# The last 128 batches of a product network as two units of 64, with four feature groups over the partitions

### What is the reference?

```python
emb = tables[jnp.arange(26)[None, :], inputs]          # 2048 x 26 x 64, fp32
flat = emb.reshape(2048, 26 * 64)
lz = flat @ lin_w + lin_b                              # 2048 x 256
delta = jnp.einsum('bfe,of->boe', emb, inner_w)        # 256 x 26 weights
lp = jnp.sqrt(jnp.sum(delta * delta, axis=-1))         # 2048 x 256
h = jax.nn.relu(jnp.concatenate([lz, lp], 1) @ w1 + b1)
out = jax.nn.sigmoid(h @ w2 + b2)                      # 2048 x 1
```

### What does the change do?

Fifteen tiles stay as they are. The last 128 batches become two units of 64 (indices 15 and 16), of which each is gathered with four feature groups (of 7, 7, 6 and 6 features) by 32 batches over the partitions, and two batch halves of 32 in the free dimension. A unit has seven chunks, in blocks of 2, 2, 2 and 1, so 14 gathers, the last two of 64 rows. It runs two steps of pair products in place of four, and its sums, square root and hidden layer span 64 columns in place of 128. Copies of a block out of PSUM are two instructions where both feature-group pairs are there. The first transposes of the last unit stand ahead of the finish of the one before it. The indices of the small units come with four more loads and three more VectorE instructions.

The diff, cut to its core:

```diff
+    SB = 32
+    SMALL_BLOCKS = [range(0, 2), range(2, 4), range(4, 6), range(6, 7)]
+    SHORT_C = 6
+    START = (0, 7, 14, 20)
+    FULL = TILES - 1
+    FINAL = FULL + 1
+    FIRST_STEP = [u * STEPS for u in range(FULL + 1)] + [FULL * STEPS + SB // STEP_B]
+    def is_small(u):
+        return u >= FULL
+    def blocks(u):
+        return SMALL_BLOCKS if is_small(u) else BLOCKS
+    def half(u):
+        return SB if is_small(u) else HB
+    def rows_in(u, c):
+        return P // 2 if is_small(u) and c == SHORT_C else P
+    def landed(u, k):
+        return sum(16 * 2 * len(blocks(v)[k]) for v in range(u % BUF, u + 1, BUF))
...
+    small_dram = r_inputs.rearrange("(g b t) f -> b t g f", b=SB, t=TILES)
...
+            for fq in range(4):
+                n = SHORT_C + 1 if fq < 2 else SHORT_C
+                sp.dma_start(small_raw[fq * SB:(fq + 1) * SB, :, 0:n],
+                             small_dram[:, FULL, :, START[fq]:START[fq] + n]).then_inc(small_idx_loaded, 16)
...
-            for t in range(TILES):
-                s = t % BUF
-                if t < 2:
-                    pool.wait_ge(rows_ready, t + 1)
-                if t >= BUF:
-                    pool.wait_ge(tile_turned, (t - BUF + 1) * NB)
-                for k, chunks in enumerate(BLOCKS):
+            for u in range(FINAL + 1):
+                s = u % BUF
+                if u < 2:
+                    pool.wait_ge(rows_ready, u + 1)
+                if u == FULL:
+                    pool.wait_ge(rows_ready, 3)
+                if u >= BUF:
+                    pool.wait_ge(tile_turned, (u - BUF + 1) * NB)
+                for k, chunks in enumerate(blocks(u)):
                     for c in chunks:
+                        n = rows_in(u, c)
                         for h in range(2):
+                            idx = (small_row[0:n, (u - FULL) * 2 + h, c:c + 1] if is_small(u)
+                                   else idx_row[:, u, h, c:c + 1])
                             nc.gpsimd.indirect_dma_start(
-                                emb[s][:, c, h, :], None, table_rows,
-                                bass.IndirectOffsetOnAxis(ap=idx_row[:, t, h, c:c + 1], axis=0)
-                            ).then_inc(gathered[s][k], 16)
+                                emb[s][0:n, c, h, :], None, table_rows,
+                                bass.IndirectOffsetOnAxis(ap=idx, axis=0)).then_inc(gathered[s][k], 16)
...
+            def turn(u, k):
+                s, n = u % BUF, u * NB + k
+                pe.wait_ge(gathered[s][k], landed(u, k))
                 if n >= 1:
                     pe.wait_ge(xt_kept[(k - 1) % 2], (n - 1) // 2 + 1)
+                for i, c in enumerate(blocks(u)[k]):
+                    rows = rows_in(u, c)
+                    last = nc.tensor.transpose(turned[:, i * P:i * P + rows],
+                                               emb[s][0:rows, c, :, :].rearrange("p h e -> p (h e)"),
+                                               ident[0:rows, 0:rows])
                 last.then_inc(tile_turned, 1)
...
+            def linear(u, k):
+                s, hb = u % BUF, half(u)
+                if is_small(u):
+                    features = [start + c for c in blocks(u)[k] for start in START[0:rows_in(u, c) // SB]]
+                else:
+                    features = [fh * FH + c for c in blocks(u)[k] for fh in range(2)]
+                for f in features:
                     for h in range(2):
                         rows = slice(h * E, (h + 1) * E)
+                        nc.tensor.matmul(head[h][0:HID, 0:hb], fold[rows, f, :], xt[s][rows, 0:hb, f],
                                          start=(f == 0), stop=False)
 
+            def products(u):
+                s = u % BUF
+                turn(u, 1)
+                linear(u, 0)
+                turn(u, 2)
+                linear(u, 1)
+                turn(u, 3)
+                pe.wait_ge(xt_kept[1], (u + 1) * NB // 2)
+                for step in range(half(u) // STEP_B):
+                    n = FIRST_STEP[u] + step
                     if n >= GRAMS:
                         pe.wait_ge(pairs_kept[0], n - GRAMS + 1)
                         pe.wait_ge(pairs_kept[1], n - GRAMS + 1)
...
                                                     xt[s][rows, b0:b0 + QUAD, 0:F],
                                                     start=True, stop=True)
                     last.then_inc(gram_done, 1)
+                linear(u, 2)
+                linear(u, 3)
+
+            def finish(u):
+                s, hb, t = u % BUF, half(u), min(u, FULL)
+                kept = FIRST_STEP[u] + hb // STEP_B
+                pe.wait_ge(pairs_kept[0], kept)
+                pe.wait_ge(pairs_kept[1], kept)
                 for oh in range(OH):
                     for q in range(Q):
+                        last = nc.tensor.matmul(sums[:, oh * P:oh * P + 2 * hb], ww[:, q, oh, :],
+                                                pairs[s][:, q, 0:2 * hb], start=(q == 0), stop=(q == Q - 1))
                 last.then_inc(square_done, 1)
+                pe.wait_ge(lp_ready, u + 1)
                 for oh in range(OH):
                     for h in range(2):
+                        last = nc.tensor.matmul(head[h][0:HID, 0:hb], w1_sb[:, OH + oh, :],
+                                                lp[:, oh, h * hb:(h + 1) * hb],
                                                 start=False, stop=(oh == OH - 1))
                 last.then_inc(hid_done, 1)
+                pe.wait_ge(hid_ready, u + 1)
+                first = (u - t) * 2 * SB
+                nc.tensor.matmul(sums[first:first + 2 * hb, y_col + t:y_col + t + 1], hid[:, 0:2 * hb], w2_sb[:, :],
                                  start=True, stop=True).then_inc(y_done, 1)
...
+            turn(0, 0)
+            for u in range(FINAL):
+                products(u)
+                if u == FULL:
+                    turn(u + 1, 0)
+                finish(u)
+                if u != FULL:
+                    turn(u + 1, 0)
+            products(FINAL)
+            finish(FINAL)
+        def keep_turned(copy, u, k):
+            s, chunks = u % BUF, blocks(u)[k]
+            c0, n = chunks[0], len(chunks)
+            if not is_small(u):
+                dst = xt[s][:, :, 0:F].rearrange("p b (v c) -> p c v b", v=2)
+                return copy(dst[:, c0:c0 + n, :, :], turned[:, 0:n * P].rearrange("p (c v b) -> p c v b", v=2, b=HB))
+            dst = xt[s][:, 0:SB, 0:START[2]].rearrange("p b (v c) -> p c v b", v=2)
+            if c0 == SHORT_C:
+                return copy(dst[:, c0, :, :], turned[:, 0:2 * SB].rearrange("p (v b) -> p v b", v=2))
+            src = turned[:, 0:n * P].rearrange("p (c w v b) -> p w c v b", w=2, v=2, b=SB)
+            copy(dst[:, c0:c0 + n, :, :], src[:, 0, :, :, :])
+            dst = xt[s][:, 0:SB, START[2]:F].rearrange("p b (v c) -> p c v b", v=2)
+            return copy(dst[:, c0:c0 + n, :, :], src[:, 1, :, :, :])
...
+            def turned_block(u, k):
+                act.wait_ge(tile_turned, u * NB + k + 1)
+                keep_turned(nc.scalar.copy, u, k).then_inc(xt_kept[0], 1)
+
+            turned_block(0, 0)
+            for u in range(FINAL + 1):
+                hb = half(u)
+                turned_block(u, 2)
+                if u >= BUF:
+                    act.wait_ge(square_done, u - BUF + 1)
+                for step in range(hb // STEP_B):
+                    act.wait_ge(gram_done, FIRST_STEP[u] + step + 1)
+                    keep_pairs(nc.scalar.copy, u, step, range(0, 2)).then_inc(pairs_kept[0], 1)
+                if u == FULL:
+                    turned_block(u + 1, 0)
+                act.wait_ge(square_kept, u + 1)
+                if u > 0:
+                    act.wait_ge(hid_done, u)
+                nc.scalar.activation(lp[:, :, 0:2 * hb], square[:, :, 0:2 * hb], ACT.Sqrt).then_inc(lp_ready, 1)
+                if u not in (FULL, FINAL):
+                    turned_block(u + 1, 0)
+            act.wait_ge(y_done, FINAL + 1)
             nc.scalar.activation(y_sig[:, :], sums[:, y_col:y_col + TILES], ACT.Sigmoid).then_inc(sig_ready, 1)
...
+            dve.wait_ge(feat_ready, 6)
+            dve.wait_ge(small_idx_loaded, 4 * 16)
+            rows_of(small_raw[:, :, :], small_no[:, :, :], small_lim[:, :, :], small_feat[:, :, :], small_row[:, :, :], 2)
```

More of the change, by code:

```diff
@@ L69, in bank @@
             return ctx.enter_context(nc.psum_tensor(name, [P, BANK], fp32))
[L71 to L74, removed]
+        idx_raw = sb("idx_raw", [P, FULL, 2, FH], i32)
+        idx_lim = sb("idx_lim", [P, FULL, 2, FH])
+        idx_feat = sb("idx_feat", [P, FULL, 2, FH])
+        idx_row = sb("idx_row", [P, FULL, 2, FH], u32)
         feat_no = sb("feat_no", [P, 2 * FH], i32)
+        small_raw = sb("small_raw", [P, 4, SHORT_C + 1], i32)
+        small_lim = sb("small_lim", [P, 4, SHORT_C + 1])
+        small_feat = sb("small_feat", [P, 4, SHORT_C + 1])
```

(110 more changed lines are left out.)

### What does the profiler show before the change?

How to read it: one execution, slowest core, us unless ns; L and a number is a source line. 1 busy time by engine, 2 the same in 40 slices (tenths; PEclk the granted TensorE clock), 3 DMA queues, 4 the chain that set the end, 5 groups by cost and what they waited for, 6 DMA issues and landing times.

```text
span 545.6 us, 9205 instructions
## 1 busy us (share of the span) xinstructions
PE 354.0 (65%) x3654; PEld 308.2 (56%) x3654; DVE 178.6 (33%) x630; ACT 171.3 (31%) x580; POOL 393.7 (72%) x424
## 2 busy tenths in 40 slices
PE   1898787764946748375674738746494664837567
PEld 0597666653835637365573727636384563826456
DVE  4601616250614205161231515224061430616124
ACT  1301625251515215061340515224051420506134
POOL 6777777777777777777777777777777777777720
PEclk9999889895587856787576775778557775657757
DMA  7221222122122222222222221212212122122200
GB/s 163 26 28 26 29 28 28 28 28 28 28 26 28 28 28 26 27 28 28 26 28 28 28 26 27 28 27 28 27 28 26 28 28 26 28 28 28 28 12 2
DMA packets 20156, 16.26 MB, mean 30 GB/s; under 512 B 11794, under 2 KB 13458, under 8 KB 20114
## 3 DMA queue, kind: packets, MB, share of 16 engines
q0 software_dynamic: 13312, 13.66, 19.5%
q1 hardware_dynamic: 6144, 1.95, 1.6%
q10 hardware_dynamic: 658, 0.07, 0.1%
HBM read 15.64 MB, written 0.01 MB: 29 GB/s over the span
## 4 chain that ended last, share of the span: by engine, by line
POOL 58%; issue 19%; PE 14%; DVE 4%; SPq 2%; ACT 1%; DMA 1%; POOLq 0%; DVEq 0%
POOL emb L183 58%; PE head L225 4%; PE head L245 3%; DVE pairs L310 3%; PE sums L283 2%; PE gram L271 2%; PE turned L236 2%; SPq L157 1%; PE gram L218 1%; DMA idx_raw<-in_r_inputs_dram 1%; ACT xt L300 1%; DMA emb<-in_L_rec_tables_dram,idx_row 0%; PE gram L201 0%; PE head L289 0%; DVE linT L319 0%
## 5 line engine op out<-in xcount | busy, mean ns | idle before, releaser
L183 POOL DMA_INDIRECT emb<-in_L_rec_tables_dram,idx_row x416 | 392.7, 944 | 128.7 <-issue 126.2
L310 ACT COPY pairs<-gram 26x56 f32<-26x56 f32 (+1 forms) x512 | 122.7, 240 | 62.1 <-PE gram L271 55.3
L310 DVE COPY pairs<-gram 26x56 f32<-26x56 f32 (+1 forms) x512 | 127.8, 250 | 35.4 <-PE gram L271 27.2
L236 PE MATMUL turned<-ident,emb 128*128 128x128 f32 x208 | 51.4, 378 | 110.9 <-DMA emb<-in_L_rec_tables_dram,idx_row 94.6
L271 PE MATMUL gram<-xt 64*128 64x104 f32 x1024 | 95.8, 349 | 34.3 <-DVE pairs L310 26.4
L271 PEld LDWEIGHTS gram<-xt 64*128 64x128 f32 x1024 | 86.3, 252 | 44.3 <-ACT pairs L310 32.6
L245 PE MATMUL head<-xt,fold 64*32 64x64 f32 x1664 | 100.9, 286 | 0.0
L236 PEld LDWEIGHTS turned<-ident,emb 128*128 128x128 f32 x208 | 31.3, 184 | 121.4 <-DMA emb<-in_L_rec_tables_dram,idx_row 111.1
L245 PEld LDWEIGHTS head<-xt,fold 64*32 64x32 f32 x1664 | 89.0, 142 | 12.7 <-issue 12.3
L300 ACT COPY xt<-turned 128x512 f32<-128x512 f32 x32 | 32.6, 1020 | 192.3 <-PE turned L236 192.3
L300 DVE COPY xt<-turned 128x512 f32<-128x512 f32 (+1 forms) x32 | 22.2, 694 | 210.6 <-PE turned L236 210.6
(11 more groups left out here) (36 smaller groups left out, 45.4 us busy)
## 6 DMA issues: line engine op xcount, KB each, us to landing
emb<-in_L_rec_tables_dram,idx_row POOLq DMA_INDIRECT x416, 2.7
lin_sb<-in_L_rec_lin_w_dram SPq DMA_DIRECT2D x1, 1664.0 KB, 8.6
idx_raw<-in_r_inputs_dram SPq DMA_DIRECT2D x4, 48.8 KB, 7.1
w_sb<-in_L_rec_w_dram ACTq DMA_DIRECT2D x1, 64.0 KB
inner_sb<-in_L_rec_inner_w_dram SPq DMA_DIRECT2D x1, 26.0 KB, 2.5
idx_raw<-in_r_inputs_dram SPq DMA_DIRECT2D x1, 6.5 KB, 2.2
idx_raw<-in_r_inputs_dram ACTq DMA_DIRECT2D x1, 6.5 KB, 2.5
lin_b_sb<-in_L_rec_lin_b_dram ACTq DMA_DIRECT2D x1, 1.0 KB
```

The costliest lines, as they stand in the source:

```text
L183: nc.gpsimd.indirect_dma_start(emb[s][:, c, h, :], None, table_rows, bass.IndirectOffsetOnAxis(ap=idx_row[:, t, h, c:c + 1], axis=0)).then ...
L236: last = nc.tensor.transpose(turned[:, i * P:(i + 1) * P], emb[s][:, c, :, :].rearrange("p h e -> p (h e)"), ident[:, :])
L310: last = copy(dst[:, :, first:first + STEP_B - j:QUAD, :], src[j * SLOTS:j * SLOTS + F, :, :, j, l * Q:l * Q + nf])
```

### How fast was the old version?

| what | before |
|---|---|
| median of 3 runs | 547.72 us (547.6 to 548.42) |
| profiled execution, its own time | 547.41 us |
| its span | 545.6 us |
| busy share GpSimd, TensorE, VectorE, ScalarE | 72%, 65%, 33%, 31% |
| mean granted TensorE clock, share of full speed | 0.74 |
| granted clock from 505 to 510 us, from 515 to 537.4 us, from 537.4 to 541 us | 1.00, 0.50, 0.94 |
| chain that ended last, by engine | GpSimd 58%, issue 19%, TensorE 14%, VectorE 4% |

### Did it help?

Slower: a run takes 1.0% more time than it did.

The kernel with the two small units took 553.65 us in the median (551.97 to 554.75, 4 runs), the kernel before 547.84 us beside it: a ratio of 1.0102 (95% interval 1.0081 to 1.0124), so it is slower by about 1%. The profiled execution took 553.12 us with a span of 551.0 us, 5.4 us longer than the span before.

A forecast was written before the change was run, and what follows sets the result against it. The prediction took TensorE's chain, no longer the gathers, to set the end. Products starting 5.7 us later against 6.3 us gained behind them gave -0.6 us: 547.1 us, range 545.0 to 549.6.

The forecast's parts named there:

- gathers no longer set the end: End of the kernel: the last of 28 gathers is issued at about 524.9 us, and TensorE's chain ends later.
- the predicted end: End of the second small unit: its products start at about 532.2 us, with 12.8 us from there to the end.
- this finish: First small unit, sums to output column on TensorE: sums from 521.9 to 524.9 us, head to 527.1.
- estimate 3: Sums of a small unit: about 3 us, set beside 3.36 us measured for 128 columns.
- The rival: Small units at half clock, or copies and sums at full cost: about 1.5 us each, 550 us; slower had chance 0.18.
- The rival's other arm: Small units' two-part copies and 64-column sums cost as much as full ones: about 1.5 us each; slower had chance 0.18.
- the 6.3 us of gain: Last unit, pair products to end: 12.8 us instead of 19.1, from two pair steps in place of four and shorter sums.
- A term that was overpriced: Linear multiplications of a small unit: weight loads do not halve, so 61 ns each, as 32 took 1.96 us.

### Why was the prediction wrong?

**What was right: gathers no longer set the end.** The prediction said that two more gathers come at no cost, since TensorE's chain ends later than they do. That held: the last gather was issued at 524.71 us, and TensorE turned its rows at 534.05 without a wait.

**The main cause: the sums cost each unit as much as a whole tile, and ran mostly at the half clock.** Each unit multiplies the same 14 weight blocks as a whole tile (the trace shows two records for each, 28 in all), in front of 64 columns in place of 128. The two sets took 6.21 and 5.37 us where the prediction counted 3 for each: 5.6 of the 6.0 us by which the span, 551.0, passed the predicted end, 545.0. The first unit's finish, from its sums to its output column, so held TensorE from 522.4 to 530.8 us, 8.4 us in which the rest of the second unit's transposes could not run; the prediction had counted this finish too, with 5.2 us.

Two runs divide the loss. With both finishes kept and the sums widened to 128 columns, the kernel took 548.83 us, 0.3% above the kernel before (1.0034, interval 1.0021 to 1.0047). With both units kept but one finish behind the second, it took 545.72 us, 7 to 8 us less than the change as made (553.65) and some 1.8 less than the kernel before (547.47 beside it, 0.9971, interval 0.9951 to 0.999). So the narrow units, their two-part copies and the gathers cost nothing on balance; the second finish costs the whole loss and more, and more than half of that goes with the narrow sums.

**The step that failed: "estimate 3" for the sums.** The prediction gave each set about 3 us, from 3.36 us for 128 columns at the full clock in tile 14, and expected 64 columns to be somewhat cheaper. Two things were wrong in it. The smaller one, 0.3 us for each set, is the width, which saves next to nothing: at the full clock 28 multiplications of 64 columns took 3.31 us and 28 of 128 took 3.36. The Trainium skill, "TensorE: Matmul & The Clock Gate", section "LDWEIGHTS (loading the stationary operand)", says that a weight load's time goes by the columns of the weights, and those stayed at 128; the trace agrees: at the full clock the 28 weight loads took 3.19 us in front of 64 columns and 3.18 us in front of 128. The larger one, 2.9 and 2.1 us, is the clock, which was a full one in the estimate: the small units ran at 0.50 through the first sums, and it fell from 0.96 to 0.50 in the second.

**The clock, in numbers.** With 128 columns in the small units' sums and nothing else changed, the kernel took 548.83 us in place of 553.65: 4.8 us less for twice the columns, or 3.7 by the ratios of both to the kernel before (1.0034 and 1.0102). At one clock the wider sums are no cheaper (3.36 against 3.31 us), so the gain points to the clock: in the profile the second unit's pair products ran at 1.00, not 0.50. By what way the wider sums bring that about is not shown. The width of a set does not decide its clock alone: the first wide set took 3.36 us at a clock that was already 1.00 before it began, the second lost the clock in mid-run (4.99 us), and in the kernel before, with its last sums split into two sets of 64 columns, all 56 multiplications ran at 1.00 (6.43 us). The Trainium skill, same page, section "What's actually happening", says that the engine's clock is held back by default and that activity releases it. By busy time alone the trace does not agree: TensorE was busy for 6.19 of 6.20 us in the change's first sums and was granted 0.50, and in the second sums the clock fell while it was busy. With linear multiplications of 64 columns in place of 32 the first unit's sums ran at 1.00, the second's did not, and the kernel took 551.8 us (1.0105), no clear gain. Which activity the clock follows is not settled here.

**The rival had the right mechanism and too small a price.** The prediction named the half clock as the way to the slower side, with about 1.5 us for each unit. Against the 3.3 us of the full clock it cost 2.9 and 2.1 us in the sums, and about 1 us in each unit's pair steps, which went from products to sums in 6.5 us where 5.5 were counted: the first copy starts 2.2 us behind the first product at the half clock, and 1.25 at the full one (with the wider sums, where the second unit's products ran at 1.00, these steps took 5.6 us). The rival's other arm, that 64-column sums cost as much as full ones, held too, for 0.3 us a set.

The rows before already had the slower price. In the last tile before, whose products started at 526.50 us at a clock of 0.50, VectorE's first copy came 2.15 us later:

```profile
528.65 8.55 DVE L310 COPY pairs<-gram 26x56 f32<-26x56 f32 x32 [2.21 <-PE gram L271]
```

The prediction took 1.25 from tile 14, so it set 12.8 us at the full clock against 19.1 that had been measured mostly at the half clock, and part of the 6.3 us of gain was that difference.

**A term that was overpriced.** The prediction kept 61 ns for a linear multiplication, taken from 64 columns, and put it down to weight loads that do not halve. With 32 columns, 32 of them took 1.11 us, 35 ns each: here the columns did count. Each unit reached its products 1.1 us sooner than was counted, which hid part of the loss.

The sum closes for the profiled execution: +0.7 us for the end of tile 14, which came at 510.7 in place of 510.0; -1.1 and -1.1 for the linear multiplications and turns; +0.9 and +1.0 for the pair steps; +3.2 and +2.4 for the sums. That is 6.0 us over the predicted end of 545.0, and the span was 551.0.

### What carries over to other kernels?

Before a batch is cut into smaller units, each stage should be asked what its time goes by: what goes by the moving columns shrinks (the linear multiplications here), what goes by the weights is paid again in full for each unit (the sums: 3.3 us at either width). Units can still be gathered and prepared apart, as long as the stage that reloads the same weights runs once for all of them; that version was 0.3% faster than the kernel before, where two finishes made it 1% slower, or 0.3% with the sums at 128 columns. A duration taken from one stretch should be carried over with its granted clock, and priced at the other level as well: here the same sums of tile 14 took 3.36 us in one execution and 4.99 in another.

### What did the runs show of the hardware beyond that?

More work was faster: with 128 columns in the small units' sums the kernel took 548.83 us, with 64 it took 553.65, though at the full clock 28 multiplications cost much the same at either width (3.36 and 3.31 us). TensorE's clock fell from 0.96 to 0.50 in the midst of an unbroken run of multiplications (541.3 to 546.7 us), and with 128 columns it fell in mid-run too (4.99 us for a set). And gathers of 64 rows were hardly cheaper to issue than those of 128 rows: 0.90 us of GpSimd's time in place of 0.94.
